# Weight indices of each lot in eight slots of their own, so that every index load begins on 32 bytes

## The chip, the cores and the metric

The kernel runs on one core of a Trainium2 chip. What counts is the device time of one execution in microseconds (us), lower is better; several runs are shown by their median.

## The reference

A batch of 32 images with 32 channels and 32 x 32 pixels in fp32 is normalised per channel, cut into patches, and each patch is convolved by the one expert out of eight that a gate picks for it:

```python
x = x + conv_ref(group_norm(x))
# conv_ref: pad to 40x40, cut into 5x5 patches of 10x10 (8x8 and a border) per image
feat    = patched.mean(axis=(2, 3))
logits  = feat @ Wg + bg                                   # 8 experts
probs   = softmax(logits)
routing = one_hot(argmax(logits), 8) * probs
outs    = vmap(lambda w, b: relu(conv3x3(patched, w, 'SAME') + b))(Wexp, bexp)
combined = einsum('ne,encij->ncij', routing, outs)
y = unpatchify(combined)[:, :, :32, :32]
```

The kernel computes only the picked expert of each patch.

## The kernel before

The 32 images are taken in eight groups of four (`GROUPS`, `GI`). A group has 100 patches; its 25 patch positions are five lots of five (`LOTS`, `LOT`), and a lot holds the five positions of all four images. Each engine has its instruction list written out by hand, and semaphores alone order the engines among each other.

For a group g, SyncE loads x. VectorE takes mean and variance (`statistics`), ScalarE the root (`root`), VectorE the scale (`deviation`), ScalarE applies it (`normalise`), lays the overlapping windows out (`windows`) and issues the DMA that writes them to DRAM (`write_windows`, 1250 KB). SyncE reads them back as the upper rows of XG (`read_upper`) and makes the two other tap rows by shifts within XG (`shift`), both in three parts: lots 0 and 1, lots 2 and 3, lot 4. The read of a part waits until TensorE has done these lots of the group before; the shift waits until the read has landed. On SyncE's queue stand in a turn: the read of part 0, the load of x for three groups on, the store of the group before, the shift of part 0, the reads of parts 1 and 2, their shifts.

Meanwhile VectorE adds up the gate (`gate`), picks the expert (`routing`), and TensorE multiplies the picks with a constant matrix so that a single row of PSUM holds, per pair of patches, the place of that pair's two weight blocks in the table WP (`picks`). VectorE turns it into integers, `IDX[g % 2]` (`selection`). A lot has ten pairs: ScalarE copies the first five from WP to the ring WS, GpSimd the other five. For this each of them loads five integers from IDX into registers at the start of a lot (`pick_rows`, L127, a TENSOR_LOAD in the trace), and then makes five copies (L465 on ScalarE, L231 on GpSimd) at these places. The copies of a lot wait for the lot of the group before that used the same slot of the ring (`conv_done`).

TensorE's loop (L555) does a group per turn: 120 matmuls a lot, after lot 1 the picks for the next group, after lot 4 the gate's product. It waits for the shifts of a part and, for each lot, for `act_copied` and `pool_copied`. VectorE transposes each lot out of PSUM (`turn_lot`), weighs by the probability (`weigh`) and adds to x (`add`).

ScalarE's order in the steady state:

```python
            for g in range(GROUPS):
                copies(g, LOTS - 1)
                ...
                    exponent(g + 1)
                ...
                    normalise(g + 2)
                    windows(g + 2)
                    write_windows(g + 2)
                ...
                    act.wait_ge(index_ready, g + 2)
                    for lot in range(LOTS - 1):
                        copies(g + 1, lot)
                ...
                    root(g + 3)
```

IDX holds 57 integers: ScalarE's five for lot 0 at place 0, for lot 1 at place 5 and so on; GpSimd's from place 32 on, in the same steps of five. With four bytes each, a lot's load begins at byte 0, 20, 40, 60 or 80 from the start of its half. Both IDX buffers begin at a multiple of 64 bytes.

Of the kernel before, what the change touches and what calls it, by code (L numbers as in the profile page):

```python
# [19 lines left out]
LOT, LOTS = NB, NP // NB  # L20
# [12 lines left out]
PAIRS = LOT * GI // 2  # L33
ACT_PAIRS = 5
POOL_PAIRS = PAIRS - ACT_PAIRS
POOL_AT = 32
INDICES = POOL_AT + LOTS * POOL_PAIRS
RING = LOTS
PART = (0, 2, 4, LOTS)
SPLITS = len(PART) - 1  # L40
# [7 lines left out]
FIRST_SP = [(0, b) for b in range(GI)] + [(1, 0), (1, 1)]  # L48
FIRST_ACT = [(1, 2), (1, 3)] + [(2, b) for b in range(GI)]

C_OWN, C_CODE, C_SPAN, C_HOME, C_PAIR, C_BIAS, C_END = 0, 256, 264, 296, 496, 556, 564


def build(nc, x, wgs, wtab, ones, consts, out):
# [3 lines left out]
    with ExitStack() as ctx:  # L58
# [66 lines left out]
        def pick_rows(engine, g, at, count):  # L125

            return nc.values_load_multi_w_load_instructions(  # L127
                IDX[g % 2][0:1, at:at + count], [engine.engine], min_val=0, max_val=(E * E - 1) * PAIR,
                skip_runtime_bounds_check_because="VectorE holds the index between 0 and the table's last pair")[1]
# [25 lines left out]
        def lay_even(e):  # L155
            return (bass.AP(WP, e * E * PAIR, [[E * E * PAIR, KP], [PAIR, E], [1, NW]]),
                    bass.AP(BLK, e * NW, [[H * W, KP], [0, E], [1, NW]]))
# [65 lines left out]
        @block.gpsimd  # L223
        def _(pool):
            def copies(g, lot):
                at = g * LOTS + lot
                index = pick_rows(pool, g, POOL_AT + lot * POOL_PAIRS, POOL_PAIRS)
                if at >= RING:
                    pool.wait_ge(conv_done, at - RING + 1)
                for i in range(POOL_PAIRS):  # L230
                    last = nc.gpsimd.tensor_copy(WS[:, at % RING, ACT_PAIRS + i, :],  # L231
                                                 WP[:, bass.ds(index[i], PAIR)])
                last.then_inc(pool_copied[lot], 1)

            def spread(g):
                pool.wait_ge(own_ready, g + 1)
                if g > 0:
                    pool.wait_ge(spread_ready, g)
                if g > 2:
                    pool.wait_ge(out_ready, 2 * (g - 2))  # L240
                span = [CONST[:, C_SPAN + SPREAD * i:C_SPAN + SPREAD * (i + 1)] for i in range(2)]
                nc.gpsimd.tensor_scalar(PARTS[:, 0:SPREAD], span[0], PTWO[g % 2][:, 0:1], None, ALU.mult)
                nc.gpsimd.tensor_scalar(PARTS[:, SPREAD:], span[1], PTWO[g % 2][:, 1:2], None, ALU.mult
                                        ).then_inc(pool_chain, 1)
                pool.wait_ge(pool_chain, g + 1)
                nc.gpsimd.tensor_tensor(PBM[g % 3][:], PARTS[:, 0:SPREAD], PARTS[:, SPREAD:], ALU.add
                                        ).then_inc(spread_ready, 1)

            pool.wait_ge(table_loaded, 16)
            for e in range(E):  # L250
                last = nc.gpsimd.tensor_copy(*lay_even(e))  # L251
            last.then_inc(pairs_laid, 1)
            pool.wait_ge(pairs_laid, 3)
            for g in range(GROUPS):
                pool.wait_ge(index_ready, g + 1)
                for lot in range(LOTS):
                    copies(g, lot)
                    if lot == 1:
                        spread(g)
# [162 lines left out]
        def _(act):  # L422
# [35 lines left out]

            def copies(g, lot):
                at = g * LOTS + lot  # L460
                index = pick_rows(act, g, lot * ACT_PAIRS, ACT_PAIRS)
                if at >= RING:
                    act.wait_ge(conv_done, at - RING + 1)
                for i in range(ACT_PAIRS):
                    last = nc.scalar.copy(WS[:, at % RING, i, :], WP[:, bass.ds(index[i], PAIR)])  # L465
                last.then_inc(act_copied[lot], 1)
# [107 lines left out]
def constants(bg):  # L574
    import numpy as np

    c = np.zeros((128, C_END), np.float32)
    for b in range(GI):
        for ch in range(C):
            p, first = b * C + ch, NP * ch // C  # L580
            for i in range(SEG):
                if first + i < NP:
                    c[b * NP + first + i, C_OWN + 128 * i + p] = 1.0
                    c[p, C_HOME + GN * i + b * NP + first + i] = 1.0
                for v in range(KEEP):
                    for h in range(KEEP):
                        own = (NP * ch + NB * v + h) // C == first + i
                        c[p, C_SPAN + SPREAD * i + v * KEEP + h] = float(own)
    c[:, C_CODE:C_CODE + E] = np.arange(E) - E
    c[:, C_BIAS:C_BIAS + E] = bg  # L590
    for b in range(GI):
        for n in range(NP):
            lot, pair = n // LOT, n % LOT * 2 + b // 2
            at = lot * ACT_PAIRS + pair if pair < ACT_PAIRS else POOL_AT + lot * POOL_PAIRS + pair - ACT_PAIRS
            c[b * NP + n, C_PAIR + at] = PAIR * (1 if b % 2 else E)
    return c

# [36 lines left out]
```

## Time and profile before

| | us |
|---|---|
| median of 3 runs | 187.47 |
| lowest, highest | 186.75, 198.9 |
| span of the profiled execution | 183.0 |
| between that span and the median | 4.5 |
| busy in the span: TensorE, VectorE, ScalarE, GpSimd | 101.4, 120.7, 89.5, 76.3 |

The span runs from the first instruction to the last of one execution; all moments below are counted from its start. The median is a device time and holds what lies around the span too. Busy time counts no register instruction, so the index loads are in none of the four busy figures: they appear as idle time of their engine, with the releaser "issue".

### The profile page before, as it was taken

The numbers are of one execution on the slowest core, as the hardware profiler recorded it, in microseconds if no ns is written. First come the engines' busy times: TensorE is split into PE (matmuls) and PEld (weight loads), VectorE is DVE, ScalarE is ACT, GpSimd is POOL, SyncE is SP. The second block draws the span as 40 slices with busy tenths as digits, with TensorE's granted clock in tenths as the row PEclk, the third lists the DMA queues.
The fourth block names the chain that finished last, engine by engine and source line by source line (L and its number), as shares of the span: only waits on it lengthen the run. The fifth ranks groups of instructions, "written<-read, shape, count | busy, mean of one in ns | idle before, by whom it ended". The sixth has DMA issues, their size and how long they took to land.

```text
span 183.0 us, 11466 instructions
## 1 busy us (share of the span) xinstructions
PE 101.4 (55%) x4894; PEld 96.8 (53%) x4894; DVE 120.7 (66%) x271; ACT 89.5 (49%) x253; POOL 76.3 (42%) x236
## 2 busy tenths in 40 slices
PE   0002166483599308970699119950996089849930
PEld 0002166473598308960698019940985089749930
DVE  4897972292189575985499187856699139591274
ACT  2585046762793448352864459145834451750000
POOL 0860257653602537065604481164504392776000
PEclk9999999879579855996579855995699859965995
DMA  6993999979479996999799997999899779798503
GB/s 208 355 393 150 223 365 306 319 231 359 102 265 377 309 333 178 416 261 386 191 402 297 278 321 270 382 220 393 243 381 326 251 182 329 255 268 274 220 0 115
DMA packets 40689, 50.93 MB, mean 278 GB/s; under 512 B 31040, under 2 KB 33216, under 8 KB 39744
## 3 DMA queue, kind: packets, MB, share of 16 engines
q1 hardware_dynamic: 37360, 39.89, 68.5%
q10 hardware_dynamic: 3312, 10.86, 16.6%
q8 instruction: 5, 0.08, 0.2%
q14 instruction: 12, 0.10, 0.2%
HBM read 17.32 MB, written 14.43 MB: 174 GB/s over the span
## 4 chain that ended last, share of the span: by engine, by line
DMA 44%; PE 29%; SPq 14%; issue 5%; DVE 4%; ACT 2%; DVEq 0%; ACTq 0%
PE conv_bank L542 29%; DMA XG<-windows 20%; DMA XG<-XG 19%; SPq L179 9%; DMA windows<-WIND 3%; SPq L148 2%; SPq L138 2%; DMA XT<-x 2%; DVE BLK L346 1%; ACT WIND L455 1%; DVE STATS L274 1%; ACT XN L435 1%; DVE BLK L350 1%; DVE XT L356 1%; ACT WIND L452 1%
## 5 line engine op out<-in xcount | busy, mean ns | idle before, releaser
L542 PE MATMUL conv_bank<-XG,WS 128*32 128x64 f32 x4800 | 89.1, 246 | 47.8 <-DMA XG<-XG 40.7
L542 PEld LDWEIGHTS conv_bank<-XG,WS 128*32 128x32 f32 x4800 | 85.9, 128 | 49.9 <-DMA XG<-XG 42.2
L231 POOL COPY WS<-WP 128x192 f32 x200 | 62.3, 359 | 85.6 <-issue 59.2
L465 ACT COPY WS<-WP 128x192 f32 x200 | 54.4, 348 | 67.8 <-issue 49.9
L339 DVE STREAM_TRANSPOSE YT<-conv_bank 128x320 f32<-128x320 f32 x40 | 19.3, 498 | 10.1 <-PE conv_bank L542 10.1
L524 PE MATMUL logit_bank<-GATE,CONST 128*100 128x8 f32 x40 | 6.1, 262 | 23.4 <-DVE GATE L304 23.4
L346 DVE STREAM_TRANSPOSE BLK<-YT 128x1024 f32<-128x1024 f32 x8 | 18.2, 2276 | 1.1
L274 DVE BATCH_NORM_STATS2 STATS<-XT 128x6 f32<-128x512 f32 x16 | 10.2, 680 | 13.1 <-DMA XT<-x 13.1
L524 PEld LDWEIGHTS logit_bank<-GATE,CONST 128*100 128x100 f32 x40 | 5.2, 199 | 24.8 <-issue 14.4
L446 ACT COPY WIND<-XN 128x2500 f32<-128x2500 f32 x6 | 14.4, 2398 | 0.2
L290 DVE TENSOR_REDUCE ROWSUM<-XN 128x136 f32<-128x1360 f32 x8 | 12.3, 1534 | 2.4 <-ACT XN L435 2.4
L356 DVE TENSOR_TENSOR XT<-BLK,XT 128x256 f32<-128x256 f32 x32 | 11.8, 423 | 0.1
L435 ACT ACTIVATE XN<-XT,NEGMR,RSTD 128x1024 f32<-128x1024 f32 x8 | 10.2, 1270 | 1.4 <-DVE NEGMR L286 1.4
L350 DVE SCALAR_TENSOR_TENSOR BLK<-BLK,PBM 128x1024 f32<-128x1024 f32 x8 | 9.9, 1236 | 0.3
L322 DVE RECIPROCAL PROB<-LSUM 100x1 f32<-100x1 f32 x8 | 1.3, 164 | 12.3 <-ACT LEXP L440 12.3
L251 POOL COPY WP<-BLK 128x768 f32<-128x768 f32 x8 | 6.9, 905 | 4.8 <-DMA BLK<-wtab 4.8
L530 PE MATMUL pick_bank<-PROB,CONST 100*128 100x1 f32 x36 | 5.9, 266 | 2.8 <-DVE PROB L322 2.8
L530 PEld LDWEIGHTS pick_bank<-PROB,CONST 100*128 100x128 f32 x36 | 5.1, 204 | 3.7 <-DVE PROB L322 2.9
L309 DVE SCALAR_TENSOR_TENSOR LOGIT<-logit_bank,CONST 100x8 f32<-100x8 f32 x8 | 1.1, 137 | 6.8 <-PE logit_bank L524 6.8
L295 DVE TENSOR_REDUCE SUMS<-ROWSUM 128x25 f32<-128x250 f32 x8 | 5.0, 627 | 0.3
L281 DVE TENSOR_SCALAR NEWT<-ROOT,VAR 128x1 f32<-128x1 f32 x8 | 2.2, 272 | 4.4 <-ACT ROOT L427 4.4
L302 DVE TENSOR_TENSOR PROD<-WGS,SUMS 128x400 f32<-128x400 f32 x8 | 4.6, 575 | 0.3
(39 smaller groups left out, 54.5 us busy)
## 6 DMA issues: line engine op xcount, KB each, us to landing
XG<-XG SPq DMA_DIRECT2D x30, 490.0 KB, 3.6
windows<-WIND ACTq DMA_DIRECT2D x7, 1250.0 KB, 6.5
XG<-windows SPq DMA_DIRECT2D x60, 125.0 KB, 3.9
XT<-x SPq DMA_DIRECT2D x8, 512.0 KB, 5.7
XG<-XG SPq DMA_DIRECT2D x16, 240.0 KB
out<-XT SPq DMA_DIRECT2D x7, 512.0 KB, 5.6
XG<-windows SPq DMA_DIRECT2D x32, 62.5 KB
XG<-ones SPq DMA_DIRECT2D x1, 1250.0 KB, 9.1
```

The lines of the kernel that those rows point to most:

```text
L179: sp.dma_start(rows, source[:, first:last]).then_inc(upper_loaded[part], 16)
L231: last = nc.gpsimd.tensor_copy(WS[:, at % RING, ACT_PAIRS + i, :], WP[:, bass.ds(index[i], PAIR)])
L274: last = nc.vector.bn_stats(STATS[:, 6 * h:6 * h + 6], XT[g % XB][:, HALF * h:HALF * (h + 1)])
L290: nc.vector.tensor_reduce(bass.AP(ROWSUM, 0, [[NB * PITCH, 128], [NB, H + 2], [1, KEEP]]), bass.AP(XN, 0, [[PITCH * PITCH, 128], [PITCH, H ...
L339: nc.vector.transpose(to, conv_bank[at % NCB][:, 0:LOT * PIX].rearrange("p (n s q) -> p n s q", s=2, q=SQ)).then_inc(bank_free[lot], 1)
L346: then_next(nc.vector.transpose(BLK[:].rearrange("p (v h s q) -> p v h s q", v=KEEP, h=KEEP, s=2), blocks))
L350: then_next(nc.vector.scalar_tensor_tensor(patches, patches, 0.0, prob, ALU.max, ALU.mult))
L356: last = nc.vector.tensor_tensor(rows, strip, rows, ALU.add)
L435: nc.scalar.activation(inside, XT[g % XB][:].rearrange("p (h w) -> p h w", w=W), ACT.Identity, bias=NEGMR[:], scale=RSTD[:]).then_inc(norm ...
L446: nc.scalar.copy(*patches_of_image()).then_inc(windows_ready, 1)
L465: last = nc.scalar.copy(WS[:, at % RING, i, :], WP[:, bass.ds(index[i], PAIR)])
L542: last = nc.tensor.matmul(o, WS[:, lot, n % LOT * 2 + b // 2, column:column + C], taps, start=kx == 0, stop=kx == TAPS - 1)
```

## The change

Every lot gets eight places in IDX instead of five, and GpSimd's half begins behind ScalarE's five lots at place 40. A lot's load still takes five integers, and begins at byte 0, 32, 64, 96 or 128 of its half. IDX and the constant matrix behind it grow from 57 to 80 columns; the three free places of each lot are filled from zero columns. No instruction is added, removed or moved on any engine.

```diff
-POOL_AT = 32
-INDICES = POOL_AT + LOTS * POOL_PAIRS
+SLOTS = 8
+POOL_AT = LOTS * SLOTS
+INDICES = 2 * LOTS * SLOTS
...
-C_OWN, C_CODE, C_SPAN, C_HOME, C_PAIR, C_BIAS, C_END = 0, 256, 264, 296, 496, 556, 564
+C_OWN, C_CODE, C_SPAN, C_HOME, C_PAIR, C_BIAS, C_END = 0, 256, 264, 296, 496, 576, 584
...
             def copies(g, lot):
-                index = pick_rows(pool, g, POOL_AT + lot * POOL_PAIRS, POOL_PAIRS)
+                index = pick_rows(pool, g, POOL_AT + lot * SLOTS, POOL_PAIRS)
...
             def copies(g, lot):
-                index = pick_rows(act, g, lot * ACT_PAIRS, ACT_PAIRS)
+                index = pick_rows(act, g, lot * SLOTS, ACT_PAIRS)
...
-            at = lot * ACT_PAIRS + pair if pair < ACT_PAIRS else POOL_AT + lot * POOL_PAIRS + pair - ACT_PAIRS
+            at = lot * SLOTS + pair if pair < ACT_PAIRS else POOL_AT + lot * SLOTS + pair - ACT_PAIRS
```

## Rows read from the trace of the kernel before

**Rows 1.** Part 4 of the page: the chain that ended last, by engine.

```profile
DMA 44%; PE 29%; SPq 14%; issue 5%; DVE 4%; ACT 2%; DVEq 0%; ACTq 0%
```

**Rows 2.** The same chain in order of time: start us, us, what.

```profile
77.90 5.07 DMA XG<-windows
...
83.66 4.96 DMA XG<-XG
...
88.66 5.91 PE conv_bank L542 x235
```

**Rows 3.** Stretches, all engines: us, busy (count) by engine, PEclk, DMA share, GB/s.

```profile
36.00:39.20 3.20, 3.20 (x140) 3.20 (x136) 3.04 (x5) 2.40 (x2) 2.92 (x9) 0.54 0.52 123
39.20:45.00 5.80, 2.97 (x197) 2.64 (x185) 3.17 (x8) 2.02 (x8) 1.72 (x6) 1.00 1.00 376
69.00:72.40 3.40, 2.89 (x110) 2.89 (x114) 1.83 (x7) 2.92 (x9) 2.95 (x10) 0.50 0.53 123
72.40:81.00 8.60, 8.21 (x507) 7.87 (x498) 8.43 (x14) 4.05 (x8) 1.64 (x6) 0.96 1.03 357
88.00:92.00 4.00, 3.35 (x128) 3.35 (x132) 1.71 (x7) 3.50 (x13) 2.68 (x10) 0.50 0.73 177
92.00:105.00 13.00, 8.82 (x494) 8.46 (x486) 9.33 (x15) 6.63 (x17) 3.95 (x13) 0.89 1.01 325
```

**Rows 4.** Line 127, the index loads, whole and in windows: ns min/median/max, first and last start.

```profile
L127 ACTq TENSOR_LOAD <-IDX x40: 532/1824/4298, 21.7 to 162.7; - x40
L127 POOLq TENSOR_LOAD <-IDX x40: 561/1532/4042, 20.8 to 163.7; - x40
L127 ACTq TENSOR_LOAD <-IDX x1: 1832/1832/1832, 75.9 to 75.9; - x1
L127 ACTq TENSOR_LOAD <-IDX x3: 2426/2502/2952, 78.2 to 84.2; - x3
L127 ACTq TENSOR_LOAD <-IDX x3: 1111/1112/2794, 23.5 to 30.0; - x3
L127 POOLq TENSOR_LOAD <-IDX x1: 1178/1178/1178, 161.9 to 161.9; - x1
L127 ACTq TENSOR_LOAD <-IDX x1: 548/548/548, 162.7 to 162.7; - x1
```

**Rows 5.** ScalarE in order of time: start us, us, what, idle before it and its releaser.

```profile
38.46 0.33 ACTq L478 DMA_DIRECT2D windows<-WIND  x1
...
87.23 1.36 ACT L465 COPY WS<-WP 128x192 f32 x5 [2.09 <-issue]
88.50 0.20 ACT L425 ACTIVATE LN<-VAR 128x1 f32<-128x1 f32 x1
...
94.60 0.33 ACTq L478 DMA_DIRECT2D windows<-WIND  x1
...
108.17 0.20 ACT L425 ACTIVATE LN<-VAR 128x1 f32<-128x1 f32 x1
```

**Rows 6.** VectorE in order of time.

```profile
84.54 1.28 DVE L274 BATCH_NORM_STATS2 STATS<-XT 128x6 f32<-128x512 f32 x2 [2.96 <-DMA XT<-x]
...
86.10 0.15 DVE L277 TENSOR_SCALAR VAR<-MV 128x1 f32<-128x1 f32 x1
...
106.80 0.15 DVE L277 TENSOR_SCALAR VAR<-MV 128x1 f32<-128x1 f32 x1
```

**Rows 7.** TensorE in order of time.

```profile
40.95 1.99 PE L542 MATMUL conv_bank<-XG,WS 128*32 128x64 f32 x127 [0.77 <-issue]
47.63 0.85 PE L542 MATMUL conv_bank<-XG,WS 128*32 128x64 f32 x19 [4.69 <-issue]
...
75.37 5.25 PE L542 MATMUL conv_bank<-XG,WS 128*32 128x64 f32 x360
...
169.53 0.26 PE L532 MATMUL pick_bank<-CONST,LPICK 100*1 100x57 f32 x2
```

**Rows 8.** Part 3 of the page: the queue of TensorE's code.

```profile
q8 instruction: 5, 0.08, 0.2%
```

## The prediction

> **What bounds the kernel now.** I read the chain that ended last first. DMA holds 44% of it and TensorE 29%, and no line of it is an index load or a WS copy [rows 1]. One turn of it in order of time shows why [rows 2]: the upper rows of the first ten patches are on their way for 5.07 us, the two shifts inside XG for 4.96 us, and then TensorE runs lots 0 and 1 for 5.91 us and releases the next upper read. The reader is to see that ScalarE and GpSimd, which fill WS, stand nowhere in this loop.
>
> Then the DMA share by stretch [rows 3]. In a turn the DMA engines are partly idle for about 3.4 us while TensorE works on lots 0 and 1 (0.53 from 69.0 to 72.4), and full for the 8.6 us after it (1.03). The next turn repeats it: 0.73 from 88 to 92, 1.01 from 92 to 105. In the full stretch lie the shifts of lots 2 to 4, the write of the windows (1.25 MB), the next upper read, x and out. So what is moved inside a full stretch wins nothing; only work that moves from it into the idle stretch does.
>
> Then the index loads [rows 4], which count as no busy time. There are 40 on ScalarE, 0.53 to 4.30 us, median 1.82, and 40 on GpSimd. Sorted by lot they fall in two kinds. Lots 0 and 4, at bytes 0 and 80, reach the floor of 0.53 us or come near it (0.548 for the last lot 4 on ScalarE). Lots 1 to 3, at bytes 20, 40 and 60, never go under 1.11 us: 1.111 and 1.112 for two of the first group, 1.178 for a lot 3 on GpSimd. The moment does not explain it: that load of 1.178 us ran from 161.9 us, and ScalarE's lot 4 of 0.548 from 162.7, inside the same microsecond. Both floors look like one fetch and two. Under DMA traffic both grow: 1.832 for a lot 0, 2.426 to 2.952 for lots 1 to 3. Byte 80 is a multiple of 16 and not of 32, so the trace puts the line at 16 bytes; starts at 32 bytes satisfy it too.
>
> **What the loads cost ScalarE.** After the change each load of lots 1 to 3 should take half: in the group that starts at 75.9 us they sum to 2.426 + 2.502 + 2.952 = 7.88 us [rows 4], so 3.9 us go from ScalarE's queue. Nearest rows as bounds: 3 x 0.55 us if they fell to the floor (6.2 us saved), 3 x 1.83 if each were like the loaded lot 0 (2.4 saved). I take the half, as the two floors stand 1 to 2. GpSimd gets the same and hands on nothing but pool_copied.
>
> The copies themselves are early already: lot 3 of that group is copied from 87.23 us on [rows 5], and TensorE starts lot 0 of that turn at 88.66 [rows 2] and reaches lot 3 more than 7 us after that (5.91 us of lots 0 and 1, then lot 2). So act_copied and pool_copied are worth 0 in the steady turns. What remains is the work behind the copies on ScalarE: root, lot 4, normalise, the window copy and the DMA issue of the windows at 94.60 [rows 5]. How far does this move? root needs VAR, which VectorE finishes at 86.10 + 0.15 = 86.25 us because it waited 2.96 us for x [rows 6]; ScalarE came to root at 88.50 [rows 5]. So root moves 2.25 us at most, whatever the loads save; with the wait of normalise for the scale that VectorE derives after the routing, I take 1.9 us. In the turn after it VAR is done at 106.95 and root ran at 108.17 [rows 5, 6], so 1.2 us. Four turns have this pattern; I let these two stand for all.
>
> **What an earlier window write is worth.** At 92.7 us instead of 94.60 it still falls in the full stretch, which began at 92.0 [rows 3]. The upper read behind it needs the shifts, the write and itself moved, in whatever order, so it lands when it did: 0 us. To gain, the write would have to be issued before 92.0, that is 2.6 us or more earlier. Upper bound if it were: the idle part, 0.47 x 3.4 = 1.6 us in the one turn and 0.27 x 4 = 1.1 in the other, so up to 1.6 x 4 = 6.4 us. Lower bound: moved ahead of the shift of lot 4, the write makes TensorE wait for that lot by its own length, 1.25 MB at the 357 GB/s of the full stretch [rows 3] = 3.5 us. In the turn of 69 us lots 2 to 4 end at 75.37 + 5.25 = 80.6 us [rows 7] and would end at 84.1. The upper read of the later patches that waits for them is queued on SyncE behind the two shifts of the first ten. The first shift goes out when the upper read has landed (77.90 + 5.07 = 82.97), the second from 83.66 [rows 2], so SyncE asks for lots 2 to 4 at about 84.3. The cover holds by 0.2 us; without it, every turn would be longer by what is missing. I take 0 for the four turns, nearest to the row of 92 to 105.
>
> **The first pass of TensorE** is the one place where the write meets the chain. TensorE stops three times there; the last two stops are 0.77 us before 40.95 and 4.69 us before 47.63, for nothing that a semaphore shows [rows 7], and only in the first turn of its loop. The instruction queue of that time has 5 packets of 0.08 MB [rows 8], so these are waits for code that comes over the same DMA engines. The write of group 2 is issued at 38.46 us [rows 5] between them. Its ScalarE work follows the loads of group 0, lots 1 to 3, of 2.794, 1.112 and 1.111 us [rows 4]. Half of them is 2.5 us; I take off 0.2 for the wait on VectorE's second routing, which then comes last behind lot 1. So it moves 2.3 us, to about 36.2. There the DMA engines are at 0.52, after it at 1.00 (36.0 to 39.2, 39.2 to 45.0) [rows 3]. Filling 0.48 x 3.2 = 1.5 us lets the full stretch end up to 1.5 us earlier, and the last code packet with it; but the packet for the second stop then lies beside the write and may come later by some part of it. Bounds: 1.5 us gained, 0.5 us lost, the second a part of the write's 3.5 us, as its other parts are rival B. I take the middle to the better side, -0.7 us, since the long stop is the one behind the full stretch.
>
> **Small additions.** The pick product for the indices goes from 57 to 80 columns: 0.26 us [rows 7] x 80/57 = 0.36, that is +0.1 us, on the chain once, in the last turn; in the others it lies beside the upper read that lot 1 has already released. The index conversion on VectorE grows by 23 elements and the constants by 20 columns, both under 0.05 us and beside other work. The order on all engines is unchanged.
>
> **Sum.** Span 183.0 - 0.7 + 0.1 = 182.4 us. The span stands 4.5 us under the median of 187.47, so 182.4 + 4.5 = **186.9 us**. Under 2% (3.7 us) either way is about what a measurement of this kernel can tell from no change.
>
> **Rivals.**
> A, faster: the write does reach the idle stretch, since x lands earlier too or the loads gain more. For it: ScalarE goes from the first index load at 75.9 us to the write at 94.6, nearly a whole turn, with those loads in it. Against: VAR, which waits for x on the DMA queue. Price up to 6.4 us + 1.5 in the first pass; half of it gives 183.5, all of it 179.6. Chance 0.16.
> B, slower: in the first pass the code packet before 40.95 gets in behind the whole write of group 2 instead of ahead of it. The 0.77 us stop grows by up to 3.5 us (the write's length above), and the long stop gives 0.7 back: +2.8, 190.2 us. It decides if that packet is asked for after about 37 us. For it: the stops show that code waits under load. Against: issued at 36.2 us, the write would be most of the way through when TensorE runs dry at 40.2. Chance 0.12.
> C, the change doesn't do what it says: a load costs by its registers, five each, and not by its start. The Trainium skill has such a rule, about 200 ns per register for a register load even in bulk (Runtime: NRT & Kernel Launch, Instruction fetch mechanics). By it five registers are 1.0 us wherever they start. The trace speaks against it: 0.548 us for five at byte 80 and 1.11 at bytes 40 and 60 [rows 4]. If loads stayed, only the +0.1 us would be left: 187.6. Chance 0.08.
> D, slower: the write moves in front of the shifts of lots 2 to 4 and holds conv_done beyond the point where SyncE asks for it. Price: what goes beyond the 0.2 us of cover above, up to 1 us where it gets ahead of both shifts and they crawl beside it, x 4 = up to 4 us, 191.5. It decides from 3.7 us of delay on. Chance 0.04. The Trainium skill says that a DMA engine goes round its queues packet by packet (DMA: Bandwidth & Descriptors, Queues, rings and completion order). By it the write would only share with the shifts, and the delay would be about half of 3.5 us, and nothing would be lost.
>
> **How the numbers follow.** My forecast, loads halved and time nearly unchanged, has 0.60, from 185.6 to 188.2 (first pass from -1.5 to +0.5, and the two runs of before lie 0.7 us apart). A, B, C and D have the rest. To hold 8 in 10 the range takes in half of A and most of B: 183.8 to 189.8. Faster by over 2% (under 183.7) is A from half its price on, 0.11, and a tail of the forecast, 0.02: 0.13. Slower by over 2% (over 191.2) needs D or B at full price: 0.05. Within 2%: 0.82.
>
> **What would show it.** Right: loads of lots 1 to 3 down to a floor near 0.55 us and about half in load; root right behind VAR on ScalarE; the window writes of four turns issued 1 to 2.5 us earlier after lot 1; TensorE's waits for XG as long as now. Wrong: writes that start before the full stretch and shorter waits for XG (A), a longer stop before 41 us (B), unchanged loads (C), or new waits between lots 1 and 4 that carry into the next turn (D). A stop in the first pass that differs by more than 2 us would break the sum while the rest holds.

## The result and the profile after

The changed kernel takes 189.81 us (median of 4 runs, 188.74 to 191.53) against 187.11 for the kernel before (4 runs): **1.0187 [1.0108, 1.0267]** times the time. The ratio compares the faster executions of both kernels (those over 1.5% above the fastest of their kernel are left out, of before the one of 198.9), so it is not the ratio of the two medians, and some ratios below rest on few executions (four of twelve for late_lot3, three of six for late_lot3_fives). The forecast was 186.9 in a range from 183.8 to 189.8. The profiled execution of after took 189.94 us with a span of 188.1, so only 1.8 us lie around the span, not 4.5: the profiled execution of before, span 183.0, corresponds to about 184.8 us, a little under the shortest of its four runs (185.9). The 5.1 us between the two traces therefore overstate a loss of 1.9%, some 3.5 us; places and mechanisms are read from them below, the size from the ratios.

The index loads of after, whole and then those of the group that starts at 78 us (lot 0, then lots 1 to 3), and two more windows: ns min/median/max, first and last start.

```profile
L128 POOLq TENSOR_LOAD <-IDX x40: 552/1253/1881, 20.8 to 165.5; - x40
L128 ACTq TENSOR_LOAD <-IDX x40: 533/1020/2155, 21.6 to 163.6; - x40
L128 ACTq TENSOR_LOAD <-IDX x1: 1813/1813/1813, 78.0 to 78.0; - x1
L128 ACTq TENSOR_LOAD <-IDX x3: 540/1033/1639, 80.3 to 83.5; - x3
L128 ACTq TENSOR_LOAD <-IDX x4: 538/594/1067, 23.4 to 29.8; - x4
```

The loads did what was forecast. Lots 1 to 3 come down to 0.54 us, and in the group at 78 us they sum to 3.21 us where they were 7.88 [rows 4].

What came of it on ScalarE and VectorE, in order of time, with the idle time ahead and its releaser:

```profile
35.65 0.32 ACTq L479 DMA_DIRECT2D windows<-WIND  x1
...
89.77 0.20 ACT L426 ACTIVATE LN<-VAR 128x1 f32<-128x1 f32 x1 [3.77 <-DVE VAR L278]
...
96.36 0.33 ACTq L479 DMA_DIRECT2D windows<-WIND  x1
```

```profile
88.02 1.29 DVE L275 BATCH_NORM_STATS2 STATS<-XT 128x6 f32<-128x512 f32 x2 [4.06 <-DMA XT<-x]
...
89.58 0.15 DVE L278 TENSOR_SCALAR VAR<-MV 128x1 f32<-128x1 f32 x1
```

ScalarE is early and waits 3.77 us for VAR, which waits 4.06 us for x. root now runs right behind VAR, where before it came 2.25 us later [rows 5, 6]. The saved time became a wait, and the window write moved forward only as far as VAR lets it. In the first pass nothing of that kind holds it: 35.65 us instead of 38.46 [rows 5].

TensorE of after in the first pass and in the turn of 71 us:

```profile
35.84 4.46 PE L543 MATMUL conv_bank<-XG,WS 128*32 128x64 f32 x214 [1.92 <-DMA XG<-XG]
43.27 1.99 PE L543 MATMUL conv_bank<-XG,WS 128*32 128x64 f32 x127 [2.97 <-issue]
48.84 0.85 PE L543 MATMUL conv_bank<-XG,WS 128*32 128x64 f32 x19 [3.59 <-issue]
...
77.60 3.56 PE L543 MATMUL conv_bank<-XG,WS 128*32 128x64 f32 x240
82.89 1.88 PE L543 MATMUL conv_bank<-XG,WS 128*32 128x64 f32 x120 [1.73 <-DMA XG<-XG]
```

The stop before the 127 matmuls is 2.97 us where it was 0.77, the one before the 19 matmuls 3.59 where it was 4.69 [rows 7]: 1.1 us longer together. What ends these stops can be read in the queue of TensorE's code, q8 [rows 8], taken in narrow windows beside the queue of the windows' write, q10 (packets, MB, share of 16 engines): of after from 36.0 to 40.8 us, where q8 has no packet, and from 40.8 to 41.0; then of before from 38.6 to 38.8, where q10 has none.

```profile
q10 hardware_dynamic: 142, 1.28, 68.5%
q1 hardware_dynamic: 772, 0.30, 26.3%
...
q8 instruction: 1, 0.02, 28.2%
q10 hardware_dynamic: 2, 0.00, 0.6%
```

```profile
q8 instruction: 1, 0.02, 27.5%
```

The write has 144 packets. In after TensorE's third code packet moves from 40.88 to 41.79 us, behind 142 of them; in before from 38.69 to 39.56, ahead of nearly all (they move from 39.29 to 43.82). TensorE runs out of work at the same moment in both, at 40.3 and 40.2 us, and starts again 1.5 and 1.4 us after the packet's end. Over all profiles of the study there are 58 stops of this kind, and each ends 1.2 to 1.6 us after the end of a code packet. So these are waits for code, as the prediction had inferred, and the earlier write has got in front of it. When a packet was asked for, no row shows.

In the later turn lots 2 to 4 ran in one piece before [rows 7]; now lot 4 waits 1.73 us for its shift (1.43 to 1.82 in the other later turns).

SyncE's issues of the four DMAs that fetch the next upper rows (start, busy), of after and then of before, in turns 1, 2 and 5:

```profile
56.49 4.93 SPq L180 DMA_DIRECT2D XG<-windows  x4
77.00 4.92 SPq L180 DMA_DIRECT2D XG<-windows  x4
...
138.92 5.17 SPq L180 DMA_DIRECT2D XG<-windows  x4
```

```profile
54.47 3.45 SPq L179 DMA_DIRECT2D XG<-windows  x4
74.86 3.92 SPq L179 DMA_DIRECT2D XG<-windows  x4
...
133.37 3.45 SPq L179 DMA_DIRECT2D XG<-windows  x4
```

The first upper read of turn 1 goes out 2.0 us later. Of these, 0.95 us are there before the write of group 2 is issued (the first of TensorE's three stops ends at 32.41 us, before at 31.46), so they are not that write's; the other 1.1 are the two stops above. From turn 2 to turn 5 a turn takes (138.92 - 77.00)/3 = 20.64 us, before (133.37 - 74.86)/3 = 19.50. The issues themselves have become slow: 4.9 to 5.3 us for the four in turns 2 to 5, before 3.5 to 4.8.

The chain that ended last, first as a whole, then one turn of it in order of time:

```profile
DMA 38%; SPq 28%; PE 19%; issue 6%; DVE 4%; ACT 2%; DVEq 0%; ACTq 0%
```

```profile
77.00 1.01 SPq L180
78.06 1.39 SPq L180
79.50 1.48 SPq L180
81.02 5.70 DMA XG<-windows
86.73 0.62 SPq L149
```

In this profile the share of SyncE's own queue has risen from 14% to 28% [rows 1]. That share says where the chain lies and not what was lost: hold_both below has 29% and loses 0.4%. In the turn shown, the last of the four reads is asked for 4.0 us after the first and lands 9.7 us after it; before it was asked for at 77.90, 3.0 us after the first (74.86 above), and landed after 8.1 [rows 2]. The window write of that turn had been issued at 75.49, 1.5 us ahead of the first read; before at 74.92, 0.06 us behind it.

The DMA engines in that time (stretch, busy by engine, PEclk, DMA share, GB/s), of after and then of before:

```profile
77.00:81.00 4.00, 4.00 (x246) 3.81 (x245) 3.26 (x8) 1.07 (x5) 0.71 (x3) 1.00 1.01 385
81.00:83.00 2.00, 0.27 (x20) 0.11 (x12) 1.90 (x5) 1.23 (x6) 1.63 (x5) 1.00 1.05 274
83.00:86.00 3.00, 2.22 (x124) 2.04 (x123) 0.96 (x2) 3.00 (x12) 1.84 (x7) 1.00 0.77 134
```

```profile
76.00:80.00 4.00, 4.00 (x302) 4.00 (x294) 3.93 (x9) 1.37 (x5) 1.52 (x5) 1.00 1.01 335
80.00:82.00 2.00, 1.13 (x49) 0.88 (x37) 1.55 (x3) 1.22 (x5) 1.12 (x4) 1.00 1.38 306
```

Before, all four reads were queued when the write was through, and moved at 306 GB/s. After, the write is through (81.75 us) when the fourth read has only just been asked for (81.02), and the DMA engines fall to 0.77 and 134 GB/s. So far this is only a reading; the runs below test that the moment of the write is the cause.

### The profile page after: what moved, and what is told of

Read it like the earlier page. It is cut to its first block, busy times and chain, and to the rows that moved or that the text cites. A ratio compares the mean times of both kernels' runs of the same rounds, so it can differ in the third digit from the quotient of the medians.

```text
span 188.1 us, 11466 instructions
## 1 busy us (share of the span) xinstructions
PE 101.5 (54%) x4894; PEld 96.0 (51%) x4894; DVE 120.5 (64%) x271; ACT 89.2 (47%) x253; POOL 76.5 (41%) x236
## 4 chain that ended last, share of the span: by engine, by line
DMA 38%; SPq 28%; PE 19%; issue 6%; DVE 4%; ACT 2%; DVEq 0%; ACTq 0%
DMA XG<-windows 22%; SPq L180 21%; PE conv_bank L543 19%; DMA XG<-XG 12%; SPq L149 5%; DMA windows<-WIND 2%; SPq L139 2%; DMA XT<-x 2%; DVE BLK L347 1%; ACT WIND L456 1%; DVE STATS L275 1%; ACT XN L436 1%; DVE BLK L351 1%; DVE XT L357 1%; ACT WIND L453 1%
## 5 line engine op out<-in xcount | busy, mean ns | idle before, releaser
L543 PEld LDWEIGHTS conv_bank<-XG,WS 128*32 128x32 f32 x4800 | 85.0, 127 | 59.4 <-DMA XG<-XG 49.2
L466 ACT COPY WS<-WP 128x192 f32 x200 | 53.5, 348 | 56.0 <-issue 31.4
L275 DVE BATCH_NORM_STATS2 STATS<-XT 128x6 f32<-128x512 f32 x16 | 10.2, 681 | 18.2 <-DMA XT<-x 18.2
L332 DVE TENSOR_SCALAR IDX<-pick_bank 1x80 int32<-1x80 f32 x8 | 1.8, 227 | 15.1 <-PE pick_bank L533 15.1
L436 ACT ACTIVATE XN<-XT,NEGMR,RSTD 128x1024 f32<-128x1024 f32 x8 | 10.2, 1272 | 2.4 <-DVE NEGMR L287 2.4
L426 ACT ACTIVATE LN<-VAR 128x1 f32<-128x1 f32 x8 | 1.6, 200 | 14.9 <-DVE VAR L278 14.9
```

Of the source, the lines that this page charges most:

```text
L275: last = nc.vector.bn_stats(STATS[:, 6 * h:6 * h + 6], XT[g % XB][:, HALF * h:HALF * (h + 1)])
L436: nc.scalar.activation(inside, XT[g % XB][:].rearrange("p (h w) -> p h w", w=W), ACT.Identity, bias=NEGMR[:], scale=RSTD[:]).then_inc(norm ...
L543: last = nc.tensor.matmul(o, WS[:, lot, n % LOT * 2 + b // 2, column:column + C], taps, start=kx == 0, stop=kx == TAPS - 1)
```

## The experiments

My first theory after the result: the earlier window writes of ScalarE do the harm, in the first pass and in the later turns. Rivals: GpSimd's loads or the wider index row do it; or the writes moved too little and should go earlier still (rival A of the prediction). All ratios are to the kernel before.

**Which engine's loads.** act_only and pool_only give the eight slots to one engine and leave the other its five packed ones.

```diff
 # act_only, from after
-                index = pick_rows(pool, g, POOL_AT + lot * SLOTS, POOL_PAIRS)
+                index = pick_rows(pool, g, POOL_AT + lot * POOL_PAIRS, POOL_PAIRS)
 # pool_only, from after
-                index = pick_rows(act, g, lot * SLOTS, ACT_PAIRS)
+                index = pick_rows(act, g, lot * ACT_PAIRS, ACT_PAIRS)
```

> ScalarE's loads begin on 32 bytes, GpSimd's stand in fives as before (index columns stay 80). Theory 1 (the window write, issued by ScalarE, comes about 1 us earlier in the turn, gets in front of the shift of lot 4 and of the next upper reads, SyncE's issues slow to 1.4 us and the DMA engines run dry after it): as slow as the whole change, ratio 1.013 to 1.025, and TensorE waits 1.4 to 1.8 us for the shift of lot 4 in the turns 2 to 5. Rival (GpSimd's earlier copies, or its traffic, do it): ratio within 1.000 to 1.006. Rival (the wider index row and constants do it): slow here and with GpSimd alone.

> GpSimd's loads begin on 32 bytes, ScalarE's stand in fives as before (index columns stay 80). Theory 1 (ScalarE's earlier window write): ratio within 0.996 to 1.005, no wait for the shift of lot 4 beyond 0.4 us, the upper reads issued at 0.6 to 1.4 us as before. Rival (GpSimd's copies, or the wider row and constants): 1.013 to 1.025.

Measured: act_only 1.0138 [1.0065, 1.0211], pool_only 0.9994 [0.9943, 1.0045]. The intervals are apart, and both kernels have the wider index row. GpSimd's loads and the wider pick show nothing beyond 0.5%; the loss comes with ScalarE's loads. With it comes lot 4's wait for its shift: 0.99 to 1.76 us in turns 2 to 5 of act_only, none in pool_only. In act_only the window write of the first pass stands at 35.44 us and the stop behind it is 3.42 us, as in after.

**Holding the writes back.** With the loads of after, ScalarE waits with the write of group 2 (hold_first), with those of the later groups (hold_steady) or with all (hold_both) for a lot of TensorE that ends about where the write stood before.

```diff
             def write_windows(g):
                 act.wait_ge(windows_ready, g + 1)
+                if g == 2:                                        # hold_first, hold_both
+                    act.wait_ge(conv_done, 3)
+                if g > 2:                                         # hold_steady, hold_both
+                    act.wait_ge(conv_done, LOTS * (g - 2) + 2)
```

> All loads on 32 bytes, and the window writes of groups 3 to 7 wait on ScalarE until lot 1 of the turn is done, the moment at which SyncE may issue the next upper read. Theory 1: the four turns lose what they had gained in length, some 0.6 to 1 us each, so the ratio falls to 1.000 to 1.010; what stays is the first pass, 1 us or less. Rival (the first pass alone, code packets behind the earlier write of group 2): ratio stays 1.013 to 1.025.

> All loads on 32 bytes; only the window write of group 2 waits, until lot 2 of the first turn is done (about 38 us). Theory 2 (the first pass is the whole loss: that write, 2.8 us earlier, lies in front of TensorE's code packet): ratio 0.998 to 1.006. Theory 1 (the turns 2 to 5 lose by the earlier writes): ratio 1.010 to 1.018. Half and half would be 1.006 to 1.010.

> As hold_steady, and the write of group 2 waits until lot 2 of the first turn is done, about where it was issued before the change (38.5 us). Theory 1 with the first pass as a second part: ratio 0.996 to 1.005, TensorE's stop near 41 us back from 3 us to about 1. Rival (the first pass gives nothing): the same as hold_steady within its interval.

Measured: hold_steady 1.0148 [1.0068, 1.0228], hold_first 1.0132 [1.0033, 1.0232], hold_both 1.0044 [1.0001, 1.0087]. Only the last interval is apart from that of after: 1.4 of the 1.9% come back when all writes are held, with the fast loads still in place. Alone, neither share is shown: hold_steady and hold_first each came out in the range of the theory that puts the whole loss into the other part, and gave back 0.4 and 0.55%, inside their uncertainty. The figure of hold_steady is not firm either: its six executions lie between 184.16 and 189.18 us, and the mean of the two shortest (184.16, 186.35) is only 1.0015 times that of before's fourteen shortest. The wait also stands in ScalarE's queue ahead of the next group's copies, so a hold moves these back with the write; late_lot3 below, where the write stands behind the copies, speaks to that. TensorE of hold_both in the first pass:

```profile
41.12 1.99 PE L547 MATMUL conv_bank<-XG,WS 128*32 128x64 f32 x127 [0.71 <-issue]
46.43 0.65 PE L547 MATMUL conv_bank<-XG,WS 128*32 128x64 f32 x19 [3.32 <-issue]
```

Its write at 38.38 us gives the stop of before, 0.71 instead of 2.97 us, and the code packet moves from 38.69 us again.

**Other places for the write.** late_lot3 and late_lot1 issue all window writes only behind the copies of lot 3 or lot 1 of the next group; late_lot3_fives is late_lot3 with the loads of before. early_order, with the loads of before, brings the write forward by the copies of the last lot.

```diff
 # late_lot3 (late_lot1: lot == 1)
-                    write_windows(g + 2)
...
                         copies(g + 1, lot)
+                        if lot == 3 and g + 2 < GROUPS:
+                            write_windows(g + 2)
 # early_order, from before
-                copies(g, LOTS - 1)
+                if g == 0 or g + 2 >= GROUPS:
+                    copies(g, LOTS - 1)
...
                     write_windows(g + 2)
+                    if g > 0:
+                        copies(g, LOTS - 1)
```

> All loads on 32 bytes; in every turn the write of the windows is issued behind ScalarE's copies of lots 0 to 3 of the next group, some 9 us after lot 1 instead of about 1 us before the end of it. If the place of the write in front of the next upper read and of the code packet is what counts, the upper read lands about 3.5 us earlier in five turns, the DMA work per turn (17 to 18 us) becomes the bound, and the first pass has no write in it: ratio 0.93 to 0.975. If only the sum of the work in the full stretch counts, whatever its order, the ratio stays 0.99 to 1.01.

> As late_lot3, but the write stands behind the copies of lot 1, some 5 us after lot 1 of the turn, about where the shift of the first ten patches is issued. Place theory: faster than before too, but less than late_lot3, since the write may get in front of that shift: ratio 0.95 to 0.99. Sum theory: 0.99 to 1.01.

> The kernel before, index loads in fives, with the write where late_lot3 has it. If the index loads matter only through the place of the write: within 0.7% of late_lot3. If shorter loads are worth something by themselves once the write is out of the way: slower than late_lot3 by over 1%.

> Index loads in fives as before; on ScalarE the copies of lot 4 stand behind the window write instead of ahead of it, from the second turn on, so the writes of groups 3 to 7 are issued about 2 us earlier by another road than the loads. If the earlier write costs the steady turns what the whole change lost there (0.6 us a turn): ratio 1.005 to 1.012, TensorE waits 1 to 2 us for the shift of lot 4, turns of 20.2 to 20.7 us. Rival (the write's place in the turn costs nothing, the loss is in the loads themselves or in the first pass): 0.996 to 1.004.

Measured: late_lot3 1.0079 [0.9969, 1.0189], late_lot1 1.0168 [1.007, 1.0266], late_lot3_fives 1.0132 [1.0015, 1.025], early_order 1.0013 [0.9963, 1.0064]. The gain expected of a late write did not come: late_lot3 fits the theory that only the sum of the work counts, late_lot1 lies above both ranges. With the write in this late place the fast loads show no cost (late_lot3 against late_lot3_fives), though the intervals are wide; this speaks against the earlier copies as the cause. A late write frees the upper read (its four issues take 2.6 us in late_lot3) and is paid elsewhere: in late_lot3 all of lots 2 to 4 then wait for their shift.

```profile
75.53 6.87 PE L544 MATMUL conv_bank<-XG,WS 128*32 128x64 f32 x360 [3.59 <-DMA XG<-XG]
```

early_order came out in the range of its rival, that the place of the later writes costs nothing. It settles little: its writes moved only 0.3 to 0.8 us in turns 2 to 4 against the first upper read, and 3.2 us in turn 5.

**Rival A: let x come earlier.** VAR waits for x, so x_early8 (loads of after) and x_early5 (loads of before) ask for it at the end of the turn before.

```diff
-                if g > 0 and g + 3 < GROUPS:
-                    if g + 3 >= XB:
-                        sp.wait_ge(out_stored, 16 * (g + 3 - XB + 1))
-                    load_x(g + 3)
...
                     shift(sp, g + 1, 2)
+                if g + 4 < GROUPS:
+                    if g + 4 >= XB:
+                        sp.wait_ge(out_stored, 16 * (g + 4 - XB + 1))
+                    load_x(g + 4)
```

> All loads on 32 bytes, and x of a group is asked for at the end of the turn before, behind the last shift, instead of behind the upper read. VAR then no longer waits for x, and ScalarE's shorter loads can move the window write by some 4 us, into the stretch in which the DMA engines are half idle. If the place of the write decides: ratio 0.965 to 0.99. If the order in the queue costs nothing and only the sum of DMA work counts: 0.995 to 1.005.

> The same early x with the loads in fives. ScalarE's loads then set when the write goes, about where it goes now: ratio 0.995 to 1.005, and slower than x_early8 by 1% or more if the place of the write decides; equal to it if only the sum of DMA work counts.

Measured: x_early8 1.0205 [1.0145, 1.0265], x_early5 1.0217 [1.0147, 1.0286]. In x_early8 the writes do reach the idle stretch, 5.9 us ahead of the upper read on average over turns 2 to 4, and nothing is won. Both kernels lie above all the ranges expected of them, and with the loads of before, too, x costs 2.2% in its new place. One turn of x_early8 shows lots 2 to 4 waiting for their shift:

```profile
80.23 6.85 PE L543 MATMUL conv_bank<-XG,WS 128*32 128x64 f32 x360 [3.97 <-DMA XG<-XG]
```

With x early the fast loads are worth nothing (x_early8 against x_early5). This is no clean test of rival A, as moving x costs something by itself. By its profile, the loss of x_early8 lies from turn 1 to turn 2 (56.04 to 79.77 us, 23.7; after 20.5), while from turn 2 to turn 5 its turns are 19.90 us, shorter than after's 20.64.

**The first write alone.** first_late5 has the loads of before and moves only the write of group 2, behind lot 3 of the first turn. first_late8 is the same with the loads of after, first_late_pool8 with GpSimd's alone. first_late_hold8 and first_late_hold8b add to first_late8 a wait ahead of the later writes.

```diff
-                    write_windows(g + 2)
+                    if g > 0:
+                        act.wait_ge(conv_done, LOTS * g + 2)   # hold8 only; hold8b: + 3
+                        write_windows(g + 2)
...
                     for lot in range(LOTS - 1):
+                        if g == 0 and lot == 3:
+                            act.wait_ge(conv_done, 4)
+                            write_windows(2)
                         copies(g + 1, lot)
```

> Index loads in fives as before; only the window write of group 2 moves, behind lot 3 of the first turn (from 38.5 to about 43 to 46 us). If TensorE's code packets of the first pass wait behind that write: its long stop shrinks from 4.7 us to 2 to 3 and the ratio is 0.990 to 0.998. Rival (the packets wait for themselves, whatever else is in flight): stops unchanged, ratio 1.000 to 1.006.

> All loads on 32 bytes, and the window write of group 2 behind lot 3 of the first turn, which gave 0.993 with the loads in fives. What is over 0.993 is what the later turns lose: first-pass theory alone 0.990 to 0.996; both parts 0.998 to 1.004; later turns alone over 1.005.

> ScalarE's loads in fives, GpSimd's on 32 bytes, the window write of group 2 behind lot 3 of the first turn. If the loss of the later turns is ScalarE's alone: 0.988 to 0.998, as with all loads in fives. If GpSimd's shorter loads lose there too: 1.000 or more.

> As first_late8, and the later window writes wait on ScalarE for lot 1 of their turn. If the later turns lose by the earlier write: 0.991 to 0.997 and below first_late8 by 0.5% or more. If they lose nothing, or lose by something else: equal to first_late8.

> As first_late_hold8 (1.0004), but the later window writes wait for lot 2 of their turn, some 2 us longer, so that most of the next upper read is asked for ahead of the write. If the place behind those reads is the better one: 0.985 to 0.997. If the write then gets in front of x and of the shift of the first ten patches, and costs there what it saves: 0.998 to 1.01.

Measured: first_late5 **0.9932 [0.9892, 0.9973]**, first_late8 1.0079 [1.0006, 1.0151], first_late_pool8 0.9973 [0.9909, 1.0037], first_late_hold8 1.0004 [0.9924, 1.0084], first_late_hold8b 1.0028 [0.9966, 1.0089]. first_late5 beats both kernels. first_late8 came out where the loss of the later turns alone was expected, and first_late_hold8b in the range of no gain from a write behind the reads. The write of first_late5 goes out at 41.74 us, and its first pass stops for 4.3 us where before stopped 5.5:

```profile
41.08 1.99 PE L546 MATMUL conv_bank<-XG,WS 128*32 128x64 f32 x127 [1.53 <-issue]
45.83 0.53 PE L546 MATMUL conv_bank<-XG,WS 128*32 128x64 f32 x19 [2.77 <-issue]
```

With the first write in this one place, the fast loads of ScalarE cost 1.5% (first_late8 against first_late5, intervals apart), and those of GpSimd nothing that shows. This is a loss with the first write in the same place in both, so it lies elsewhere: by the reading above, in the later turns. Holding the later writes gives 0.75% of it back by the middle values (first_late_hold8), with intervals that overlap, and less than the 0.991 to 0.997 expected.

**The first write earlier still, with slow loads.** early_first5 puts the copies of lots 3 and 4 of group 0 behind that write.

```diff
-            copies(0, 3)
...
-                copies(g, LOTS - 1)
+                if g > 0:
+                    copies(g, LOTS - 1)
...
                     write_windows(g + 2)
+                if g == 0:
+                    copies(0, LOTS - 2)
+                    copies(0, LOTS - 1)
```

> Index loads in fives as before; ScalarE copies lots 3 and 4 of group 0 behind the window write of group 2, so that this write is issued at about 35 us instead of 38.5, as after the change, and nothing else moves. First-pass theory: ratio 1.006 to 1.013, TensorE's stop before 41 us grows from 0.8 to 2 or 3 us. Rival (the later turns are the whole loss): 0.997 to 1.003.

Measured: 0.9981 [0.991, 1.0053]. The expectation missed. The write stood at 33.85 us, earlier than after's, and the stops were short:

```profile
39.89 5.41 PE L545 MATMUL conv_bank<-XG,WS 128*32 128x64 f32 x221 [1.11 <-ACT WS L465]
45.76 0.53 PE L545 MATMUL conv_bank<-XG,WS 128*32 128x64 f32 x19 [0.46 <-issue]
```

So "earlier is worse" does not hold for the first write in general, and the code packets show why. With the write issued at 35.4 to 36.6 us the third packet moves from 40.6 to 41.3 (six profiles); with the write at 38.1 to 42.1 it moves ahead of the write or with its first packets, from 38.0 to 39.2 (twelve). In early_first5 the write is through at 39.81 us, and the packet moves from 39.54, a microsecond or more earlier than in those six.

**Which start counts.** In align ScalarE's loads start at 16 modulo 32 bytes, GpSimd's at 8 modulo 32.

```diff
+ACT_AT = 4
-POOL_AT = LOTS * SLOTS
+POOL_AT = 50
...
+                index = pick_rows(act, g, ACT_AT + lot * SLOTS, ACT_PAIRS)
```

> Index loads of ScalarE begin 16 bytes behind a multiple of 32 in every lot, those of GpSimd 8 bytes behind one. If a start at 16 bytes is enough: ScalarE's shortest load of lots 1 to 3 is 0.53 to 0.57 us and GpSimd's of every lot 1.1 or more. If 32 bytes are needed: both 1.1 or more. If 8 bytes are enough: both 0.53 to 0.57.

One execution, 189.02 us, so it says nothing sure of the time; its loads:

```profile
L129 POOLq TENSOR_LOAD <-IDX x40: 1162/1984/4711, 20.6 to 169.2; - x40
L129 ACTq TENSOR_LOAD <-IDX x40: 528/938/2304, 21.6 to 163.0; - x40
```

A start at a multiple of 16 bytes is enough for the fast load; 8 bytes is not.

**Profiles side by side**, one execution each: issue of the first-pass write, first upper read of turn 1, mean turn (from the first upper read of turn 2 to that of turn 5, over 3), and mean time of the four read issues in turns 2 to 5, us.

| loads of ScalarE, writes | kernels | write | read of turn 1 | turn | four issues |
|---|---|---|---|---|---|
| fives, as before | before | 38.46 | 54.47 | 19.50 | 4.18 |
| fives, later writes free (early_order: brought forward) | pool_only, early_order, first_late5, early_first5, first_late_pool8 | 39.3, 38.8, 41.7, 33.9, 41.2 | 54.9, 53.4, 53.3, 53.5, 52.9 | 20.15 (20.03 to 20.38) | 4.40 |
| 32 or 16 bytes, later writes free | after, act_only, hold_first, first_late8, align | 35.7, 35.4, 38.2, 41.7, 36.0 | 56.5, 55.9, 54.9, 53.3, 55.2 | 20.40 (20.17 to 20.64) | 4.94 |
| 32 bytes, later writes held | hold_steady, hold_both, first_late_hold8 | 35.7, 38.4, 41.9 | 54.7, 53.2, 53.6 | 19.88 (19.64 to 20.24) | 4.57 |

First pass: a write at 35.4 to 36.6 us gives a first upper read of turn 1 at 55.7 on average (6 profiles, 54.7 to 56.5), one at 38.1 to 39.3 gives 54.2 (6, 53.2 to 54.9), one at 41.2 to 42.1 gives 53.6 (6, 52.9 to 54.2). About 1.5 us go with the place that after gives the write. Two profiles lie outside these groups: early_first5 (33.9, read at 53.5) and late_lot3_fives (44.1, read at 55.8, behind a first stop 1.4 us longer than before's). Later turns: free writes behind fast loads make a turn some 0.25 to 0.5 us longer than fives or held writes (0.9 longer than before), and the four issues about 0.4 to 0.5 us longer. The single values overlap (act_only's turn is 20.17); it is the means, and the ratios above, that point the same way.

The six profiles that the table leaves out say what the issues are worth by themselves. With the write behind all four issues these take 2.6 us (first_late_hold8b, late_lot1, late_lot3, late_lot3_fives), and the turns are 20.16, 20.45, 20.21 and 20.24 us, no shorter than the others; x_early8 and x_early5 have 19.90 and 20.39 with issues of 3.3 and 4.4 us.

What goes with the place of the write is the time from the first issue of the upper read until it has landed, in turns 2 to 4 of all profiles. With the write issued at most 0.5 us behind or 0.35 us ahead of that first issue, it is 7.7 to 8.4 us (18 turns); with the write 0.75 to 1.55 us ahead, 8.8 to 10.2 us in twelve turns of thirteen, and 7.4 in one, which is before's. Still further ahead it falls again (8.3 to 9.7 us with a lead of 1.55 to 3 us, 6.1 to 8.2 beyond). Part of this comes back in the rest of the turn: in after the read takes 2.0 us more of a turn than in before on average, and the turn is 1.1 longer.

## Why the prediction was wrong

1. **The bound** was read rightly: neither loads nor WS copies came into the chain, and taking 4.7 us of loads off ScalarE in a turn bought nothing.

2. **The loads** came as forecast, and better in the group shown: 3.21 us for the three where half would have been 3.9. Rival C is out, and a row of [rows 4] had already said so. By the Trainium skill (Runtime: NRT & Kernel Launch, Instruction fetch mechanics), a register load costs about 200 ns a register; an estimate from that figure gives five registers 1.0 us wherever they start. The traces disagree: 0.53 us from a multiple of 16 bytes, 1.16 us from a multiple of 8 (align).

3. **How far root and the write move**: to VAR, as worked out. In the one turn shown the write now goes out 1.5 us ahead of the first upper read instead of beside it; over turns 2 to 4 it is 1.3 us ahead on average, before 0.25.

4. **The step that failed: "the upper read behind it needs the shifts, the write and itself moved, in whatever order, so it lands when it did: 0 us".** The order mattered. The reads are not all queued when the write starts: SyncE has to issue four of them, one by one, and behind a write that was already under way these issues took 1.0 to 1.5 us each. The last read was then asked for when the write was nearly through, the DMA engines ran at 0.77 in what I had called a full stretch, and the read landed 9.7 us after its first issue instead of 8.1 (9.8 instead of 7.8 on average over turns 2 to 4). Shown by runs: the loss follows ScalarE's loads (act_only, pool_only), it is there with the first write moved out of the way (first_late8 against first_late5), and most of the whole loss goes when all writes are held (hold_both). Read from the traces, not tried by itself: how the lead of the write delays the read. The slow issues alone are not the link: in first_late_hold8, where the write goes out level with the first issue, the four take 4.9 us as in after, and the read lands after 7.8 us as in before. TensorE's waits for XG, which I had said would stay as long, rose: see the last column of TensorE's group, of before and then of after (busy, mean ns | idle before, and how much of it ended by XG).

```profile
L542 PE MATMUL conv_bank<-XG,WS 128*32 128x64 f32 x4800 | 89.1, 246 | 47.8 <-DMA XG<-XG 40.7
```

```profile
L543 PE MATMUL conv_bank<-XG,WS 128*32 128x64 f32 x4800 | 88.8, 244 | 56.2 <-DMA XG<-XG 46.5
```

Of the 8.4 us more of idle time, 5.8 are ended by XG.

5. **The first pass, -0.7 us, had the wrong sign.** The write moved 2.8 us (2.3 forecast) and the stop before 41 us grew from 0.77 to 2.97 while the long one gave back 1.10. That is rival B's mechanism at less than half its price, +1.1 us in the stops against +2.8: the code packet moved behind the write, at 40.88 us instead of 38.69. I had given it 0.12, with the argument that a write issued at 36.2 would be most of the way through when TensorE runs dry. It was: TensorE ran dry at 35.84 + 4.46 = 40.3 us and the write's last packet ended at 40.89. What the argument left out is what follows, 0.9 us for the packet itself and 1.5 from its end to the next matmul, so TensorE still waited 2.97. The first-pass places of the write that cost less (33.85, 38.4, 41.7) show that this term is not ordered by "earlier" or "later": it depends on whether the write lies ahead of the packet and is still under way.

6. **Rival D's place, without its price.** Lot 4 does wait, 1.4 to 1.8 us a turn, for a shift that now lies beside the write. But SyncE asks for lots 2 to 4 only after both shifts of the first ten patches, whose first is issued at 86.73 us, and lot 4 ends at 82.89 + 1.88 = 84.8. The cover held because the upper read itself had become later. D's other thought, that the write would only share with the shifts at about half, is not what the trace shows: from 77.4 to 81.7 us of after the write's queue had 77.1% of the engines' time and SyncE's 22.7%.

7. **Rival A** did not happen: VAR held root and with it the write, as the prediction had argued against it. Writes brought into the idle stretch by an earlier x (x_early8) won nothing as a whole, though that run cannot part the write from the cost of moving x. No other place tried for the later writes, about 6 us ahead of the first issue, 3, 4 or some 8 behind it, beat the kernel before, whose writes lie near that issue by the slowness of its loads; that this is the best place is not shown.

8. **The 4.5 us around the span** were 1.8: the median of the three runs had been paired with the profile of a shorter execution. The forecast's 186.9 is 184.2 on the profile's own scale; against before's own execution it was a forecast of -0.6 us, against a measured ratio of 1.0187.

What stays open is the split. From the ratios, moving the first write back is worth 0.55% (hold_first against after), holding the later ones 0.9 and 0.75% (hold_both against hold_first, first_late_hold8 against first_late8), each with an uncertainty of its own size; hold_steady, whose figure is not firm, would give 1.0% and 0.4%.

## What to carry to other kernels

Where a step off the critical path gets faster, follow it to the first DMA that it issues, and ask what that DMA will now stand in front of: here bytes moved inside a full stretch were not free to change their order, because the reads behind them were not yet queued. Ask too whether code is on its way at that moment. If an engine's slowness was holding a transfer at a good moment, look for a place to give it on purpose: that won with the slow loads (first_late5: 0.9932). Making the engine faster bought nothing even so (first_late_hold8: 1.0004).

## What the runs showed of the hardware

- A register load of five integers takes 0.53 us when it starts on a multiple of 16 bytes and 1.11 to 1.16 us at starts of 8 (align) or of 20, 40 and 60 bytes [rows 4]. Both were longer in busy stretches of the DMA engines: 1.83 us for the fast one at 75.9 us, where their share was 1.03 [rows 3, 4], and in align up to 2.3 us for a fast one and 4.7 for a slow one. The Trainium skill (DMA: Bandwidth & Descriptors, Latency and other measured facts) puts the floor of such a load at about 600 ns; the fast ones come a little under it.
- One DMA issue on SyncE took 0.62 us in the median of before's upper reads, and 1.0 to 1.5 us three times in a row (77.00 to 79.50 above) while a 1.25 MB write of ScalarE's queue was under way. That write had 77.1% of the DMA engines' time while it moved.
- The first pass of TensorE's loop stops up to three times for nothing that a semaphore shows (0.46 to 5.5 us for the last stop). These are waits for code: each of the 58 stops in all profiles ends 1.2 to 1.6 us after the end of a 16 KB packet of its instruction queue, and a packet can lie behind a long write (38.69 us in before, 40.88 in after).
